# An eight-core transformer block in one launch: another order of the previous tile's mixing and norm work inside the projection stage

**Profile.** How to read it: one execution, slowest core, us unless ns; L and a number is a source line. 1 busy time by engine, 2 the same in 40 slices (tenths; PEclk the granted TensorE clock), 3 DMA queues, 4 the chain that set the end, 5 groups by cost and what they waited for, 6 DMA issues and landing times.

```text
span 3914.9 us, 63037 instructions; the slowest of 8 cores (3898.2 to 3914.9 us)
## 1 busy us (share of the span) xinstructions
PE 3408.6 (87%) x20958; PEld 1720.1 (44%) x21175; DVE 1788.7 (46%) x3780; ACT 1623.6 (41%) x2872; POOL 372.0 (10%) x559
## 2 busy tenths in 40 slices
PE   1056788999989998999989998999989998999799
PEld 0024434544445444544445444544445444544344
DVE  5525416661265406661366406661366406661343
ACT  3535437551464316541464316551464316451222
POOL 0100002000110002000110002000110002000100
PEclk7577799999999999999999999999999999999899
DMA  7898695865541565245531564135531564145214
GB/s 237 237 232 165 180 272 125 163 137 179 164 108 50 141 209 126 64 93 188 161 104 49 139 209 129 63 92 188 160 105 50 141 210 127 63 92 182 82 65 108
DMA packets 306016, 546.99 MB, mean 140 GB/s; under 512 B 224489, under 2 KB 224651, under 8 KB 273642
## 3 DMA queue, kind: packets, MB, share of 16 engines
q0 software_dynamic: 62384, 343.25, 30.6%
q1 hardware_dynamic: 242170, 182.92, 17.8%
q10 hardware_dynamic: 1152, 16.78, 1.5%
HBM read 490.26 MB, written 57.93 MB: 140 GB/s over the span
## 4 chain that ended last, share of the span: by engine, by line
PE 62%; DVE 10%; ACT 7%; DMA 6%; DVEq 6%; issue 6%; ACTq 3%; SPq 0%; POOL 0%; POOLq 0%
PE psD L1377 22%; PE psD L1618 13%; PE psD L1806 5%; PE psD L848 4%; PE psX L1822 3%; PE psY L1822 3%; DVE z L1691 2%; PE psD L877 2%; DMA dqb<-w_d 1%; PE psD L1523 1%; DMA wsl<-w_g 1%; DMA wsl<-w_u 1%; PE psD L1032 1%; ACT junk L1491 1%; DVEq L1280 1%
## 5 line engine op out<-in xcount | busy, mean ns | idle before, releaser
L1618 PE MATMUL psD<-ringq,yqf 128*128 128x512 fp8e4 x3984 | 969.2, 379 | 34.4 <-ACT tslc L1669 20.2
L1618 PEld LDWEIGHTS psD<-ringq,yqf 128*128 128x128 bf16 x3984 | 371.2, 98 | 379.3 <-issue 64.0
L1377 PE MATMUL psD<-ff,ring 128*128 128x512 bf16 x2008 | 462.2, 380 | 2.1
L848 PE MATMUL psD<-h,ring 128*128 128x512 bf16 x1480 | 351.1, 384 | 38.0 <-DMA ring<-w_v 22.8
L1389 ACT ACTIVATE hid<-psD,b1b 128x512 bf16<-128x512 f32 x128 | 87.8, 686 | 666.6 <-PE psD L1377 666.5
L1377 PEld LDWEIGHTS psD<-ff,ring 128*128 128x128 bf16 x2048 | 200.9, 98 | 243.4 <-issue 3.2
L1691 DVE SCALAR_TENSOR_TENSOR z<-psD,ystat,tslc 128x512 bf16<-128x512 f32 x256 | 191.9, 749 | 158.5 <-PE psD L1618 92.1
L1669 ACT ACTIVATE tslc<-psD,ystat 128x512 bf16<-128x512 f32 x256 | 175.6, 686 | 187.8 <-PE psD L1618 154.3
L1377 PE MATMUL psD<-h,ring 128*128 128x512 bf16 x976 | 242.8, 385 | 3.5 <-DVE do_feat L264 1.0
L1377 PE MATMUL psD<-do_feat,ring 128*128 128x512 bf16 x1024 | 241.9, 379 | 0.0
L848 PEld LDWEIGHTS psD<-h,ring 128*128 128x128 bf16 x1536 | 142.0, 99 | 224.8 <-issue 76.8
(11 more groups left out here) (324 smaller groups left out, 5194.3 us busy)
## 6 DMA issues: line engine op xcount, KB each, us to landing
ring<-s_wf POOLq DMA_DIRECT2D x117, 1024.0 KB, 6.6
x<-x SPq DMA_DIRECT2D x16, 2048.0 KB, 12.7
ringq<-s_wg POOLq DMA_DIRECT2D x64, 512.0 KB, 3.6
ringq<-s_wu POOLq DMA_DIRECT2D x64, 512.0 KB, 3.6
ringq<-s_wd POOLq DMA_DIRECT2D x64, 512.0 KB, 4.3
wsl<-w_g SPq DMA_DIRECT2D x8, 2048.0 KB, 32.0
wsl<-w_u ACTq DMA_DIRECT2D x8, 2048.0 KB, 32.1
dsb<-w_d SPq DMA_DIRECT2D x16, 1024.0 KB, 21.5
```

The source lines that it names most:

```text
L848: i = e.matmul(ps[b][:, :], sl[:, k * 512 + (m % 4) * 128:k * 512 + (m % 4) * 128 + 128], h[:, k * 512:(k + 1) * 512], start=(k == 0), sto ...
L1377: i = e.matmul(ps[b][:, :], chunk(sl, k), part(k), start=(k == 0), stop=(k == 31))
L1618: i = e.matmul(ps[b][:, :], yqf[it % 2][:, k * 512 + t2 * 128:k * 512 + t2 * 128 + 128], sl[:, k * 512:(k + 1) * 512], start=(k == 0), sto ...
```

**Old kernel.**

| quantity | value |
|---|---|
| time, median of 3 runs | 3918.69 us (3914.64 to 3919.35) |
| profiled execution: time, span of its slowest core (core 2) | 3916.47 us, 3914.9 us |
| spans of all cores | 3898.2 to 3914.9 us |
| mean granted TensorE clock, core 2, all cores | 0.955, 0.955 to 0.980 |
| busy on core 2: PE, DVE, ACT, POOL | 3408.6 (87%), 1788.7 (46%), 1623.6 (41%), 372.0 us (10%) |
| chain that ended last: PE, DVE, ACT | 62%, 10%, 7% |
| stretch 1910 to 1970 us (a projection stage) | PE busy 52.43, DVE 36.58, ACT 42.27 us |
| stretch 1970 to 2010 us (output projection, last blocks) | PE busy 34.17, DVE 29.42, ACT 27.05 us |
| stretch 2010 to 2372 us (feed-forward, next gate layer) | PE busy 349.16, DVE 143.86, ACT 129.80 us |

**Task.**

```python
x = x + attn(layernorm(x))
x = x + ffn(layernorm(x))          # ffn: 1024 -> 4096 -> 1024, ternary weights, 8-bit activations

def attn(h):                        # 16 x 2048 x 1024, 4 heads of 256
    q = silu(causal_dwconv4(h @ W_q)); k = silu(causal_dwconv4(h @ W_k)); v = silu(causal_dwconv4(h @ W_v))
    beta = sigmoid(h @ W_b)
    delta_out = delta_rule_chunkwise(l2norm(q), l2norm(k), v, beta)
    fir_s, fir_l = causal_dwconv3(v), causal_dwconv31(v)
    hid = gelu(concat([h, fir_s, fir_l, delta_out]) @ W_fuse1 + b_fuse1)
    logits = (hid @ W_fuse2 + b_fuse2).reshape(b, l, H, 4)
    p_raw = sigmoid(logits[..., 3]);  p_val = (1 - (0.01 + 0.09 * (1 - p_raw))) * p_raw
    p = (1 - p_val)[..., None] * softmax(logits[..., :3] / tau)
    o = p[..., 0:1] * fir_s + p[..., 1:2] * fir_l + p[..., 2:3] * delta_out + p_val[..., None] * v
    return rmsnorm(o, norm_w).reshape(b, l, 1024) @ W_o
```

**Modification.** No arithmetic is changed; the same instructions run in another order on four engines.

- TensorE: logits after block 0 instead of 1; the FIR transposes after blocks 3, 5, 8, 10 instead of 4, 7, 10, 13; the four transposes of the mixed and scaled output after blocks 14, 17, 18 and after the last block (20), where before two stood behind the last block and two inside the output projection.
- ScalarE: the gate's Tanh and Exp behind the eviction of block 1 instead of block 3, so ahead of the first SiLU; the squares of one chunk in two halves at steps 7 and 8, 10 and 11, 13 and 14, 16 and 17, instead of whole at 8, 11, 14, 17; the copies of the turned output at steps 15, 18, 19, 21.
- VectorE: the first scaling between the third and fourth mixture; all four squares of k ahead of the first residual sum.
- GpSimd: each `pool_o` one to three places earlier in the order of the ring's loads, and the root for k ahead of the load of `cvb 2` instead of among the roots for y.

```diff
--- before.py
+++ after.py
@@ -624,7 +624,7 @@
 
         ring_used[ring_pos[it, key, u]] = ("full" + bank, s["full" + bank].n[0] + 1)
 
-    POW_AT = {("o", 0): 0, ("o", 1): 1, ("v", 1): 2, ("cvb", 2): 3}
+    POW_AT = {("v", 0): 0, ("cv", 2): 1, ("o", 0): 2, ("v", 1): 3}
 
     def pool_norms(e, w, it, key, u):
 
@@ -643,10 +643,11 @@
             pool_o(e, w, it, POW_AT[key, u])
         if (key, u) == ("f1", 9):
             pool_ln(e, w, it + 1)
+        if (key, u) == ("cvb", 2):
+            pool_nk(e, w, it + 1)
         if key == "fs":
             pool_y(e, w, it, 0)
             pool_y(e, w, it, 1)
-            pool_nk(e, w, it + 1)
             pool_y(e, w, it, 2)
         if (key, u) == ("g", 0):
             pool_nq(e, w, it + 1)
@@ -803,7 +804,8 @@
                              wbb[:, k * 4:k * 4 + 4], start=(k == 0), stop=(k == 7))
         i.then_inc(*s["fullY0"].mark("beta", t))
 
-    MIX_AT = (4, 7, 10, 13)
+    MIX_AT = (3, 5, 8, 10)
+    TURN_O_AT = {14: 0, 17: 1, 18: 2, 20: 3}
     KSQ_DVE = (0, 1, 2, 3)
 
     def pe_k_turn(e, w, t, g):
@@ -848,10 +850,10 @@
                     i = e.matmul(ps[b][:, :], sl[:, k * 512 + (m % 4) * 128:k * 512 + (m % 4) * 128 + 128],
                                  h[:, k * 512:(k + 1) * 512], start=(k == 0), stop=(k == 7))
                 i.then_inc(*s["full" + b].mark("proj", t, c))
-            if c == 1 and mixes:
+            if c == 0 and mixes:
                 pe_logits(e, w, t - 1)
-            if c >= c1 and mixes:
-                pe_o_turn(e, w, t - 1, c - c1)
+            if c in TURN_O_AT and mixes:
+                pe_o_turn(e, w, t - 1, TURN_O_AT[c])
             if t < 2 and c in (5, 7, 9, 11):
                 pe_k_turn(e, w, t, (c - 5) // 2)
             if c in MIX_AT and mixes:
@@ -1482,9 +1484,9 @@
                 e.drain()
         i.then_inc(*s["mixed"].mark(it, c))
 
-    def act_osq(e, w, it, c):
+    def act_osq(e, w, it, c, h0=0, h1=H):
         w.wait_ge(*s["mixed"].at(it, c))
-        for hh in range(H):
+        for hh in range(h0, h1):
             o, q = c * 1024 + hh * 256, c * 4 + hh
             if hh % 2 == 0:
                 e.drain()
@@ -1910,10 +1912,7 @@
                 continue
             for c in range(NC):
                 pe_wo(e, w, it, c)
-                if c < 2:
-                    pe_o_turn(e, w, it, c + 2)
-                if front:
-                    pe_q_turn(e, w, t, c)
+                pe_q_turn(e, w, t, c)
             if front:
                 pe_proj(e, w, t, VS, len(PROJ), False)
                 if t == 1:
@@ -1959,10 +1958,12 @@
             if back:
                 dve_gate(e, w, it)
             for c in range(NC):
+                if back and front:
+                    dve_mix(e, w, it, c)
+                    if c == 2:
+                        dve_rms(e, w, it, 0)
                 if t < 2:
                     dve_k_take(e, w, t, c)
-                if back and front:
-                    dve_mix(e, w, it, c)
             if not back:
                 dve_vhead(e, w, t)
                 for g in range(4):
@@ -1975,19 +1976,18 @@
                 dve_vtail(e, w, t)
                 dve_scales(e, w, t)
             elif front:
-                dve_rms(e, w, it, 0)
                 dve_rms(e, w, it, 1)
+                dve_rms(e, w, it, 2)
                 dve_k_squares(e, w, t, 0)
-                dve_rms(e, w, it, 2)
                 dve_k_squares(e, w, t, 1)
+                dve_k_squares(e, w, t, 2)
                 dve_rms(e, w, it, 3)
+                dve_k_squares(e, w, t, 3)
+                dve_k_sum(e, w, t)
                 dve_vhead(e, w, t)
                 dve_y_sum(e, w, it, 0)
-                dve_k_squares(e, w, t, 2)
                 dve_y_shift(e, w, it, 0)
                 dve_y_sum(e, w, it, 1)
-                dve_k_squares(e, w, t, 3)
-                dve_k_sum(e, w, t)
                 dve_y_shift(e, w, it, 1)
                 dve_y_scale(e, w, it, 0)
                 dve_y_round(e, w, it, 0)
@@ -2088,13 +2088,15 @@
                 if front and c >= 2 and c % 2 == 0:
                     act_silu(e, w, t, c - 2)
                     act_silu(e, w, t, c - 1)
-                if front and back and c >= VS:
-                    act_o_take(e, w, it, c - VS)
-                if back and c == 3:
+                if back and c == (1 if front else 3):
                     act_gate(e, w, it)
                 if front and back and c in OSQ_AT:
-                    act_osq(e, w, it, OSQ_AT.index(c))
-                    act_osd(e, w, it, OSQ_AT.index(c))
+                    q, h0 = OSQ_AT[c]
+                    act_osq(e, w, it, q, h0, h0 + 2)
+                    if h0:
+                        act_osd(e, w, it, q)
+                if front and back and c - 1 in TURN_O_AT:
+                    act_o_take(e, w, it, TURN_O_AT[c - 1])
             if not back:
                 for c in range(VS, len(PROJ) + 2):
                     if c < len(PROJ):
@@ -2118,10 +2120,8 @@
                         act_d_sum(e, w, DS_ACT[n])
                 continue
             if front:
-                act_o_take(e, w, it, 2)
                 act_q_squares(e, w, t, 0)
                 act_y(e, w, it, 0)
-                act_o_take(e, w, it, 3)
                 act_q_squares(e, w, t, 1)
                 act_y(e, w, it, 1)
                 act_q_squares(e, w, t, 2)
@@ -2188,7 +2188,7 @@
                 for k in sorted(DOWN_AT):
                     act_fl(e, w, t, DOWN_AT[k])
 
-    OSQ_AT = (8, 11, 14, 17)
+    OSQ_AT = {7: (0, 0), 8: (0, 2), 10: (1, 0), 11: (1, 2), 13: (2, 0), 14: (2, 2), 16: (3, 0), 17: (3, 2)}
 
     def sp_dft(e, w, t):
```

**Effect.** New time over old: 0.9886, so faster.

The changed kernel takes 3871.48 to 3871.96 us, beside 3914.63 to 3919.35 us before: a ratio of 0.9886, 95% interval 0.9866 to 0.9906, so about 45 us less. In two of its four executions one die ran in the chip's slower state (4157 and 4387 us), and every ratio and every row in this document leaves such executions and dies out. The spans of the eight cores were 3852.8 to 3870.4 us, median 3863 us, against a median of 3907 us before. The mean granted clocks were 0.957 to 0.980, as before. The prediction said 3868 us.

A forecast was written before the change was run, and what follows sets the result against it. The prediction took TensorE to set the pace; its savings summed to about 7.6 us in each of seven passes, 53 us, counted a little less for first-pass weight loads, giving 3868 us, range 3845 to 3892 us.

The forecast's parts named there:

- The evictions' stalls: TensorE's convolutions waiting for evictions queued on ScalarE behind squares or gate, 43.4 us in 37 waits; some to go.
- the halved squares: ScalarE's queue: about 0.9 us less ahead of the critical eviction, some 2 us back from three stalls in a stage.
- a stall hidden behind the fourth turn: TensorE, projection stage: the 1.34 us convolution stall is covered by the fourth turn's wait, about 1.2 us more gained.
- The wait before the output projection: TensorE: the 2.73 us wait goes, a new 1.3 us wait for the fourth turn comes, leaving 1.4 us.
- The strongest way to a slower end: Last turn delayed by squares, root and scaling through three engines: 12 us a pass, 3950 us; chance of slower 0.05.
- the 7.6: The predicted total gain in us in each of seven passes, 53 us over the run.
- VectorE's share: VectorE sheds 3.8 us of k squares ahead of the residual sums, ending waits there and behind them: 3 us.

**Why the prediction was right, and which of its steps were off.**

**The main cause.** The change gains 45 us (ratio 0.9886, 0.9866 to 0.9906) because TensorE, which sets the pace in the projection stage, no longer waits there for work queued on ScalarE: its waits for evictions fell from 43.4 to 15.7 us over the run and the wait before the output projection from 25.3 to 6.9 us, while the turn of the fourth chunk (the transposes of the last piece of mixed and scaled output) brought 8.3 us of new waits. The sum of all its waits fell by 40 us on the mean of the cores and by 44 us on their median, and the spans fell by 44 us. That the parts of the change cause it was tested by undoing them one at a time in the changed kernel: whole squares cost 11 us, turns outside the stage 18 us, the late gate 30 us, the late k squares 15 us, each within 10 to 13 us. The last three are clear of noise. The squares' 11 us are not, by the time alone; there the trace shows the loss, with 11.6 us more waits for evictions and no other wait changed by more than 2 us.

**The evictions' stalls: right, a little too small.** The prediction took 2 us a pass for the halved squares and 1.2 us for a stall hidden behind the fourth turn, 3.2 us together; 27.7 us over seven passes are 4.0 us. The squares' three stalls were 0.36, 1.25 and 1.34 us, 2.95 together, so the 3.2 us counted a little of the last one twice. What was missing is the stall of about 1.1 us behind the gate, which the prediction named among the sources and then left out of the sum: with only the gate early in the kernel before, the waits for evictions fell by 6.9 us, 1.0 us a pass. The hiding was as it said: with the squares whole again in the changed kernel only 1.7 us a pass came back, and not the stall in front of the last convolution. The prediction laid all 43.4 us of these waits to squares and gate; some 13 us of them, 1.83 us a pass, come after the output projection, behind the scaling of the feed-forward's input, and did not move.

**The wait before the output projection: right.** Predicted 2.73 us gone and 1.3 us new for the fourth turn; measured 2.6 us gone (18.4 over seven; 16.4 on core 0 taken alone) and 1.2 us new (8.3 over seven, 1.43 at most). The strongest way to a slower end that it named, a long wait for that turn, did not come: squares, root and scaling followed each other with 1.9 us between the squares' end and the scaling. The sum given for it is also off. A wait of 12 us there, put at 12 less 7.6, or 4.4 us a pass lost and 3950 us, counts 1.3 us of this wait twice, as the 7.6 already hold them; without that it is 3.1 us a pass and about 3940 us.

**VectorE's share: too large.** The prediction gave 3 us a pass to VectorE's lighter load (two sets of squares of k fewer) ahead of the residual sums. The waits for those sums fell from 13.9 to 5.7 us, 1.2 us a pass, and the waits behind them, at the FIR's and the feed-forward's first matmuls, did not move (3.9 and 4.3 us; 6.2 and 6.4 us). At both places the trace still names a copy on VectorE as what ended the wait. This over-sized term and the under-sized one above offset each other in part: 4.0 + 2.6 - 1.2 + 1.2 = 6.6 us a pass, 46 us in seven, where 7.6 us had been predicted. That the total came so close, 3868 us against 3872, is in part luck: this term was 13 us too large over the run, the gate's stall (8 us) was missing, and so were the slower matmuls described below (4.5 us) and a new wait for weights in the first pass (3 us the other way).

**What the prediction didn't see: the parts hold each other up.** Undone one at a time, the parts give back 11 + 18 + 30 + 15 = 74 us of a gain of 45 us. The 29 us too many are about as large as the uncertainty of the four prices together; the gate shows it more clearly. Alone in the kernel before, the early gate brought nothing that could be measured (1.0003, 0.9968 to 1.0038, so at most some 13 us), and its removal from the changed kernel cost 30 us. The trace of that removal says why: the FIR transposes were moved up to blocks 3 and 5, and with the late gate the first mixture starts so late that the second chunk's transposes wait 3.0 us a pass for its PSUM banks. The early gate is what makes the earlier mixtures free. The prediction gave no price to the gate's move, nor to the moves that depend on it. The early k squares point the same way: put back late in the changed kernel they cost 15 us, and VectorE then holds TensorE up for 19.8 us, not 13.9. That the output projection now starts earlier, with no wait, would explain it; no run tests that alone.

**The table loads.** The trace shows 15 loads of the SiLU's set before and 8 after, each 1.28 us, so 9 us less on ScalarE. On their own they brought no gain that could be measured: the early gate alone in the kernel before has the same 8 loads and a ratio of 1.0003 (0.9968 to 1.0038). The Trainium skill, "ScalarE: Activation LUTs", section "What ACT_TABLE_LOAD costs", gives 1283 ns for the load and 1380 ns more for a drain at each switch to another set; the trace agrees on the load, and in the rows of the gate the Tanh ends, the load starts and the Exp follows within 1.3 us, so here the switch cost the load alone, and the measurement decides.

**A wait can cost more than its length.** The prediction priced the wait before the output projection at its own length. In the kernel before, the 15 matmuls right behind that wait took 3.40 us in 28 of the 56 projection stages (seven passes on eight cores), and 4.7 to 5.1 us in the other 28. On core 2 the granted clock was 0.70 on average over one of the longer stretches and 1.00 over one of the 3.40 us. The excess is 5.5 us a core over the run. In the changed kernel 5 stages of 56 are slow, all in the first pass, 1.0 us a core. So the change got some 4.5 us back beyond the waits themselves, and with the 40 us by which the mean sum of the waits fell, that is the 44 us by which the mean span fell. With the turns put back outside the stage, TensorE idled 2.35 us before the output projection and 21 of 28 stages on cores 0 to 3 were slow, 8.7 us a core. The Trainium skill, "TensorE: Matmul & The Clock Gate", Part 1, describes two levels of that clock, 1.2 and 2.4 GHz, with the lower one after idling; an average of 0.70 over the slow stretch agrees with part of it at the lower level.

**What stays open.** What the halves brought in the kernel before (about 15 us) is 5 us more than the waits for evictions that vanished there. Why the 15 matmuls behind the same wait take 3.40 us in one pass and 4.7 us or more in another, no run shows. The moves of the mixtures and of GpSimd's roots were not taken back on their own, so their own price is not known; only that, without the early gate, the mixtures' move costs waits.

**What to carry to other kernels.**

When one engine sets the pace and others feed it in program order, list its waits by who released them and look what stands in the releaser's queue ahead of the instruction that was waited for: cutting that piece in two or moving it by one step can be worth the wait, and no work has to be removed. Expect such moves to depend on each other: a producer has to move first (here the gate), and its move alone brought nothing that could be measured while the consumers stayed. Before pricing one move, follow its chain to the buffer that it holds, and price a wait that the next wait covers at zero.

**What the runs showed of the hardware that was not expected.**

An idle stretch of TensorE of 2.35 us in an otherwise busy stage can slow what follows, and in other passes doesn't. With the turns outside the stage one such wait was followed by a granted clock of 0.68 over 5.4 us and 1.9 us more for 15 matmuls. The kernel before shows both outcomes on core 2, by the timeline (start us, us, work, [idle before]) and by the stretches around it (stretch, us, busy PE, PEld, DVE, ACT, POOL, granted clock, DMA share, GB/s):

```profile
1090.11 3.40 PE L1523 MATMUL psD<-ring,ofeat 128*128 128x512 bf16 x15 [2.57 <-ACT ofeat L260]
...
1969.48 4.75 PE L1523 MATMUL psD<-ring,ofeat 128*128 128x512 bf16 x15 [2.73 <-ACT ofeat L260]
...
1090.10:1093.60 3.50, 3.49 (x20) 1.72 (x20) 0.69 (x1) 0.46 (x1) 0.00 (x0) 1.00 0.62 156
...
1969.40:1974.00 4.60, 4.52 (x15) 1.85 (x15) 0.69 (x1) 0.36 (x1) 0.00 (x0) 0.70 0.74 106
```

The 15 matmuls took 3.40 us at a granted clock of 1.00 in one pass and 4.75 us at 0.70 in another. The length of the wait does not tell the two apart: over the eight cores of the kernel before, waits of 2.35 us were followed 19 times by 15 matmuls in 4.7 to 5.1 us and 22 times by 15 matmuls in 3.40 us. In the changed kernel the fourth turn's stall of at most 1.43 us stands in front of the output projection instead, and in all 48 stages from the second pass to the seventh the 15 matmuls took 3.40 us.
